# Group 1's weight halves on GpSimd, and the first softmax's output in two banks

## The chip, the cores and the metric

One Trainium2 chip, all eight cores. Each core runs the same program on one of eight batch rows, with nothing exchanged between the cores. The metric is the device time of the slowest core in microseconds.

The engines are TensorE (PE; its weight loads are listed as PEld), VectorE (DVE), ScalarE (ACT), GpSimd (POOL) and SyncE (SP, which issues most loads). They run their own instruction streams and meet at semaphores.

## The reference

For each batch row (128 tokens, 512 features, float32):

```python
w = adapters[adapter_id]                       # 512 x 512, one of 8
h = x @ w.T
x1 = x + attn1(h)                              # 32 query heads, 8 key heads, 16 wide, causal
o = attn2(x1)                                  # 32 query heads, 8 key heads, 128 wide, RMS norm and RoPE on q and k,
                                               # 512 cached keys from a page table plus the 128 new ones
y = x1 + o @ kernel + bias + lora(o)           # lora: two low-rank terms, one gated
```

`attn1` ends with `out = softmax(scores) @ v`, then `out @ wo`.

## The kernel before

**Two phases.** Phase 1 is the adapter, the first attention and the residual `x1`, kept transposed as `x1T`. Phase 2 runs the second attention in eight groups, one key head with its four query heads each, and ends with the feed-forward part.

**Split float32.** From group 1 on, a product in phase 2 is made from halves: an operand is rounded to float32r (the high half, by a copy) and the remainder is its low half (by a subtraction, high from raw). A weight of a group is 128x4x768 (queries, key and value side by side), cut in four pieces of 128x768, and each piece needs a high half (`wg_h`) and a low half (`wg_l`). Group 0 is projected unsplit. Before the change, group 1's halves were made by three engines: high halves by VectorE (pieces 0 and 2, line 569) and ScalarE (1 and 3, line 968), low halves by VectorE (0 and 2, `weight_low`, line 574) and GpSimd (1 and 3, `split_weight`, line 362). From group 2 on, GpSimd makes all low halves.

**Order.** There is no planner. Each engine's program is an order written out by hand, run in that order, with waits on semaphores; so an instruction that waits holds up all that stand behind it on its engine. The orders that matter here:

- VectorE, end of phase 1: row maxima of the first softmax (`max1`, 515), evictions of transposed probabilities (`pT1_out`, 522), `inverse1` (527 to 530: reciprocal of the row sums, spread to rows), `o1_norm` (537: the output divided), `x1T_sum` (542), `cached_kT_low(0)` (652), `x1T_low` (548), `weight_low(1, 0)`, the rotation of group 0's queries (`rotate_first`, 604 to 609) and key, `scale_k` (631), ..., `weight_low(1, 2)`, `factor_b_out` (563), then group 0's softmax: `max2` (662), `inverse2` (670), `norm2` (674) for four heads, and the low halves of the transposed probabilities (`pT2_low`, 681).
- GpSimd: the key gathers, one split, the value gathers (326; they wait for the keys), the Newton steps of the RMS norm (`newton`, 373 to 384), one split, then `split_v` and the pieces of group 2.
- TensorE: scores and transposes of the first softmax, `pv1` (1191: probabilities times v), `inv1T` (1119: reciprocals transposed), `out1T` (1209: output projection), `cached_kT(0)` (1322), `proj_first` (1264: group 0's projection), the factor sums, group 0's scores (`scores2`, 1357 to 1361), group 1's projection (`proj`, 1285 to 1289), the transposes of probabilities (`p2T`, 1376), `cached_kT(1)`, `pv` (1413).

**PSUM.** Eight banks of 128x512 float32, b0 to b7. Both halves (`half` 0 and 1, four of the eight key heads each) of the first attention's output lie in b3, each in 64 partitions, over all 512 columns (four query heads of 128 tokens). `pv` accumulates in b5, which holds the next group's key and value projection until VectorE has read it.

Of the kernel before, what the change touches and what calls it, by code (L numbers as in the profile page):

```python
# [15 lines left out]
D = 512  # L16
# [54 lines left out]
def build_program(nc, I, out):  # L71
    ctx = ExitStack()
    with ctx:
# [122 lines left out]
        def x1T_bank(half):  # L196
            return (b7, b2)[half][:, 0:D // 2]
# [9 lines left out]
        def high_ready(e, g, c):  # L207
            e.wait_ge(ev(HIGH_BY[c % 2]), C // 2 * (g - 1) + c // 2 + 1)


        VECTOR_LOWS = [(1, 0), (1, 2)]

        def pool_lows(g, chunks=C):

            return C * (g - 1) + chunks - sum((gv, c) < (g, chunks) for gv, c in VECTOR_LOWS)

# [4 lines left out]
        def low_ready(e, g, c):  # L221
            if (g, c) in VECTOR_LOWS:
                e.wait_ge(ev("dv_w_low"), VECTOR_LOWS.index((g, c)) + 1)
            else:
                e.wait_ge(ev("lo_w"), pool_lows(g, pool_order(g).index(c) + 1))
# [40 lines left out]
        def sync_program(e):  # L266
            def load_weight(g):
# [3 lines left out]
                if g > 2:  # L271
                    e.wait_ge(ev("lo_w"), pool_lows(g - 2))
                since(e, "dv_w_low", sum(gv == g - 2 for gv, c in VECTOR_LOWS) and
                      sum(gv <= g - 2 for gv, c in VECTOR_LOWS))
# [41 lines left out]
        def pool_program(e):  # L316
# [40 lines left out]

            def split_weight(g, c):
# [49 lines left out]
            split_weight(1, 1)  # L408
# [5 lines left out]
            split_weight(1, 3)  # L414
# [26 lines left out]
        def vector_program(e):  # L441
# [91 lines left out]
            def o1_norm(half):  # L533
                e.wait_ge(ev("pe_pv1"), KV1 // 2)
                e.wait_ge(ev("ac_invT"), half + 1)
                cols = slice(QCOLS // 2 * half, QCOLS // 2 * (half + 1))
                e.tensor_tensor(on[:, cols], b3[:, cols], invT[:, cols], ALU.mult).then_inc(ev("dv_on"), 1)
# [32 lines left out]

            def weight_low(g, c):
                raw, hi, lo = weight_piece(g, c)
                high_ready(e, g, c)
                e.tensor_tensor(lo, raw, f32(hi), ALU.subtract).then_inc(ev("dv_w_low"), 1)  # L574
# [159 lines left out]
            def first_group():  # L734
                probabilities(0)
                split_weight(2, 0)
                cached_kT_low(1)
                new_v_low(1)
                rope_k(1)
                pT2_low(0, 0)  # L740
# [57 lines left out]
            for n in range(STEPS):  # L798
# [4 lines left out]
                if n == 4:  # L803
                    split_weight(1, 0)
            inverse1()
            split_weight(1, 2)
# [8 lines left out]
            weight_low(1, 0)  # L815
# [12 lines left out]
            weight_low(1, 2)  # L828
# [10 lines left out]
        def scalar_program(e):  # L839
# [37 lines left out]
            def invT_out(half):  # L877
                e.wait_ge(ev("pe_invT"), half + 1)
                cols = slice(QCOLS // 2 * half, QCOLS // 2 * (half + 1))
                e.activation(invT[:, cols], (b2, b0)[half][:, 0:QCOLS // 2], ACT.Copy).then_inc(ev("ac_invT"), 1)  # L880
# [197 lines left out]
            for half in range(2):  # L1078
                invT_out(half)
            split_weight(1, 1)  # L1080
            split_weight(1, 3)
# [21 lines left out]
        def tensor_program(e):  # L1103
# [78 lines left out]
            def pv1(half, members=(0, 1)):  # L1182

                e.wait_ge(ev("dv_t1"), min(R1 * (half + 1), VECTOR_STEPS))
                since(e, "ac_t1", (STEPS - VECTOR_STEPS) * half)
                e.wait_ge(ev("ac_v"), 2)
                for a in members:
                    for pr in range(HH // 2):
                        at = 2 * HD1 * (HH // 2 * half + pr)
                        j = 2 * pr + a  # L1190
                        last = e.matmul(b3[at:at + 2 * HD1, :], v_pairs[:, HH * half + j, :], flat(pT[half][:, j, :, :]),
                                        start=(a == 0), stop=(a == 1))
                        if a == 1:
                            last.then_inc(ev("pe_pv1"), 1)

            def inv1T(half):
                e.wait_ge(ev("dv_inv_rows"), half + 1)
                transposes((b2, b0)[half], flat(inv_rows[:, :, :])[:, QCOLS // 2 * half:QCOLS // 2 * (half + 1)])\
                    .then_inc(ev("pe_invT"), 1)
# [382 lines left out]
            for half in range(2):  # L1582
                inv1T(half)
# [93 lines left out]
```

## Time and profile before

| | us |
|---|---|
| median of 3 runs | 207.56 (206.88 to 207.68) |
| the profiled execution, time | 208.1 |
| the profiled execution, span of its slowest core (core 1) | 206.3 |
| TensorE busy | 194.3 (94%) |
| VectorE busy | 148.1 (72%) |
| ScalarE busy | 119.3 (58%) |
| GpSimd busy | 102.8 (50%) |

The span goes from the first to the last instruction of a core. A busy TensorE is not one at its peak, since matmuls are pipelined. What counts is where it waits, and for whom.

### The profile page before, as it was taken

To read this page: it belongs to the slowest core of one execution; us is meant where nothing else is said; L and a number is where in the kernel's file an instruction comes from. 1 tells how busy PE (TensorE), PEld (TensorE's weight loads), DVE (VectorE), ACT (ScalarE), POOL (GpSimd) and SP (SyncE) were. 2 spreads that over 40 slices of the span, in tenths; PEclk is the share of its full clock that TensorE was granted. 3 is DMA by queue.
4 is the path that set the end of the run, shared out by engine and by line. 5 is a ranking of instruction groups with operands and counts; after the bars stand their busy time and mean duration, and the time that the engine had idled before them with its cause. 6 is when DMAs were issued, how large, how long until landed. Compare 5 with 4: busy or idle time off the path is not lost.

```text
span 206.3 us, 3544 instructions; the slowest of 8 cores (202.4 to 206.3 us)
## 1 busy us (share of the span) xinstructions
PE 194.3 (94%) x1105; PEld 154.2 (75%) x1105; DVE 148.1 (72%) x390; ACT 119.3 (58%) x354; POOL 102.8 (50%) x125
## 2 busy tenths in 40 slices
PE   7669999899787999999999999999999999999994
PEld 6568553497587688688779868877995887777993
DVE  1710699447975969968898799877879987777441
ACT  2220789625158568657856774795577479564500
POOL 4600600372504794697399179539908954670000
PEclk9979999999969999999999999999999999999999
DMA  5699999679999904451623715253200500310001
GB/s 105 181 211 348 311 342 342 211 253 302 306 300 351 319 33 133 173 203 46 262 70 137 250 55 205 91 218 95 108 0 3 203 0 0 130 79 0 3 0 51
DMA packets 6388, 33.19 MB, mean 161 GB/s; under 512 B 1345, under 2 KB 1857, under 8 KB 3810
## 3 DMA queue, kind: packets, MB, share of 16 engines
q1 hardware_dynamic: 4898, 27.72, 40.2%
q0 software_dynamic: 1472, 5.24, 8.4%
q8 instruction: 9, 0.15, 0.3%
q14 instruction: 9, 0.07, 0.1%
HBM read 32.70 MB, written 0.26 MB: 160 GB/s over the span
## 4 chain that ended last, share of the span: by engine, by line
PE 75%; ACT 7%; DVE 5%; issue 5%; DMA 4%; SPq 1%; POOL 1%; DVEq 0%; ACTq 0%; POOLq 0%
PE bank L1413 12%; PE pair L1429 10%; PE bank L1376 6%; ACT p L869 5%; DMA wa<-in_w_qkv 4%; PE pair L1357 4%; PE pair L1361 4%; PE pair L1358 4%; PE pair L1376 3%; PE bank L1285 3%; PE bank L1286 2%; PE bank L1289 2%; PE pair L1457 2%; PE bank L1397 2%; PE pair L1322 2%
## 5 line engine op out<-in xcount | busy, mean ns | idle before, releaser
L362 POOL TENSOR_TENSOR wg_l<-w_raw,wg_h 128x768 fp32r<-128x768 f32 x26 | 47.7, 1866 | 15.7 <-ACT wg_h L968 13.9
L974 ACT ACTIVATE prob<-prob,stats 128x640 f32<-128x640 f32 x32 | 26.6, 832 | 15.7 <-DVE stats L662 15.7
L662 DVE CUSTOM_DVE_ANT_0 prob<-pair,key_mask,stats 128x640 f32<-128x640 f32 x32 | 28.0, 877 | 7.1 <-PE pair L1361 7.1
L389 POOL TENSOR_TENSOR qk<-qk,qk_sin 128x512 f32<-128x512 f32 x7 | 8.9, 1278 | 28.3 <-DVE qk_sin L590 28.2
L1357 PE MATMUL pair<-KT_h,QT_h 128*128 128x320 f32 x64 | 21.3, 332 | 0.5 <-DVE QT_l L641 0.5
L1429 PE MATMUL pair<-wo_w,OT 128*128 128x512 f32 x48 | 21.6, 593 | 0.0
L1361 PE MATMUL pair<-KT_h,QT_l 128*128 128x320 f32 x64 | 20.3, 318 | 0.1
L1358 PE MATMUL pair<-KT_l,QT_h 128*128 128x320 f32 x64 | 20.4, 318 | 0.0
L982 ACT ACTIVATE PT_h<-bank 128x512 fp32r<-128x512 f32 x26 | 15.4, 597 | 5.4 <-PE bank L1376 5.4
L399 POOL TENSOR_TENSOR V_l<-v_raw,V_h 128x512 fp32r<-128x512 f32 x8 | 11.7, 1462 | 13.6 <-ACT V_h L962 13.6
L681 DVE TENSOR_TENSOR PT_l<-bank,PT_h 128x512 fp32r<-128x512 f32 x26 | 17.2, 679 | 1.8 <-ACT PT_h L982 1.8
L674 DVE TENSOR_SCALAR prob<-prob,stats 128x640 f32<-128x640 f32 (+2 forms) x33 | 18.2, 575 | 0.3
L1376 PE MATMUL bank<-consts,prob 128*128 128x128 f32 x104 | 15.4, 273 | 0.1
L1429 PEld LDWEIGHTS pair<-wo_w,OT 128*128 128x128 f32 x48 | 8.7, 190 | 8.6 <-issue 8.6
L1357 PEld LDWEIGHTS pair<-KT_h,QT_h 128*128 128x128 f32 x64 | 12.6, 197 | 2.3 <-DVE QT_l L641 1.0
L1376 PEld LDWEIGHTS bank<-consts,prob 128*128 128x128 f32 x104 | 12.4, 140 | 1.5 <-issue 0.3
L1358 PEld LDWEIGHTS pair<-KT_l,QT_h 128*128 128x128 f32 x64 | 12.6, 197 | 0.8 <-issue 0.2
L869 ACT ACTIVATE p<-p,nm 128x128 f32<-128x128 f32 x32 | 12.3, 388 | 1.0 <-DVE nm L515 0.6
L1361 PEld LDWEIGHTS pair<-KT_h,QT_l 128*128 128x128 f32 x64 | 12.6, 196 | 0.4 <-DVE QT_l L636 0.4
L1413 PE MATMUL bank<-PT_h,V_h 128*128 128x512 f32 x28 | 12.9, 459 | 0.0
L1285 PE MATMUL bank<-wg_h,xT_h 128*128 128x512 f32 x28 | 11.3, 402 | 1.5 <-DVE wg_l L574 1.5
L1413 PE MATMUL bank<-PT_l,V_h 128*128 128x512 f32 x28 | 11.2, 400 | 0.0
(229 smaller groups left out, 505.3 us busy)
## 6 DMA issues: line engine op xcount, KB each, us to landing
w_raw<-in_w_qkv SPq DMA_DIRECT2D x8, 1536.0 KB, 8.0
wo_w<-in_w_o SPq DMA_DIRECT2D x8, 1024.0 KB, 6.0
wa<-in_w_qkv SPq DMA_DIRECT2D x4, 384.0 KB, 8.2
la<-in_lora_a SPq DMA_DIRECT2D x1, 1024.0 KB
wo<-in_w_o SPq DMA_DIRECT2D x1, 1024.0 KB, 20.1
kern<-in_lora_b SPq DMA_DIRECT2D x1, 1024.0 KB
kern<-in_ffn_kernel SPq DMA_DIRECT2D x1, 1024.0 KB
xT<-in_x_t SPq DMA_DIRECT2D x1, 256.0 KB, 3.3
```

What stands on the lines that cost most here:

```text
L362: e.tensor_tensor(lo, raw, f32(hi), ALU.subtract).then_inc(ev("lo_w"), 1)
L662: e.tensor_tensor_reduce(out=prob[:, h, :].rearrange("p (a k) -> p a k", a=2), in0=pair[h % 2][:, :, 0:KEYS // 2], in1=key_mask[:, :].rear ...
L674: e.tensor_scalar(out=prob[:, h, keys], in0=prob[:, h, keys], scalar1=inv2[:, h:h + 1], scalar2=None, op0=ALU.mult).then_inc(ev("dv_norm"), 1)
L869: e.activation(p1[n % 3][:, j, :], p1[n % 3][:, j, :], ACT.Exp, bias=nm1[n % 3][:, j:j + 1], scale=-1.0, accum_out=sum1[:, r, h:h + 1]).th ...
L974: e.activation(prob[:, h, :], prob[:, h, :], ACT.Exp, bias=nm2[:, h:h + 1], scale=-1.0, accum_out=sum2[:, h:h + 1]).then_inc(ev("ac_exp2"), 1)
L1285: e.matmul(b4, xT_h[:, c, :], wg_h[w][:, c, 0:QC], start=(n == 0), stop=False)
L1357: e.matmul(o, QT_h[:, hc], KT_h[:, ks2], start=True, stop=False)
L1358: e.matmul(o, QT_h[:, hc], KT_l[:, ks2], start=False, stop=False)
L1361: last = e.matmul(o, QT_l[:, hc], KT_h[:, ks2], start=False, stop=True)
L1376: last = e.transpose(t[:, P * h:P * (h + 1)], prob[:, h, P * c:P * (c + 1)], ident)
L1413: last = e.matmul(b5, v, p, start=(c == 0 and m == 0), stop=(c == KC - 1 and m == 2))
L1429: last = e.matmul(wo2_bank(i), OT[:, P * h:P * (h + 1)], wo2_w[i % 2][:, h, :], start=(h == 0), stop=(h == R2 - 1))
```

## The change

Four edits:

- GpSimd makes all eight halves of group 1's weight, two pieces as soon as the weight has landed and two after VectorE's `inverse1`, all ahead of the value gathers. VectorE and ScalarE lose theirs, and `weight_low` is gone.
- The first attention's output is written to two banks by columns: query heads 0 and 1 in b3, 2 and 3 in b2. `pv1` of the second half and `o1_norm` work bank by bank, and the output projection takes query heads 0 and 1 first where it can. The reciprocals' transposes share b0 and are copied in one instruction, and the projection's second half goes to b6.
- `cached_kT(0)` moves between the two halves of `proj_first`.
- In group 0, `pT2_low(0, 0)` moves ahead of `new_v_low(1)` and `rope_k(1)`.

```diff
         def x1T_bank(half):
-            return (b7, b2)[half][:, 0:D // 2]
+            return (b7, b6)[half][:, 0:D // 2]
+
+        def o1_bank(part):
+            return (b3, b2)[part][:, 0:QCOLS // 2]
...
-        VECTOR_LOWS = [(1, 0), (1, 2)]
...
         def low_ready(e, g, c):
-            if (g, c) in VECTOR_LOWS:
-                e.wait_ge(ev("dv_w_low"), VECTOR_LOWS.index((g, c)) + 1)
-            else:
-                e.wait_ge(ev("lo_w"), pool_lows(g, pool_order(g).index(c) + 1))
+            e.wait_ge(ev("lo_w"), pool_lows(g, pool_order(g).index(c) + 1))
...
                 if g > 2:
                     e.wait_ge(ev("lo_w"), pool_lows(g - 2))
-                since(e, "dv_w_low", sum(gv == g - 2 for gv, c in VECTOR_LOWS) and
-                      sum(gv <= g - 2 for gv, c in VECTOR_LOWS))
...
+            def split_first_weight(c):
+                raw, hi, lo = weight_piece(1, c)
+                weight_loaded(e, 1)
+                link(e.tensor_copy(hi, raw), "w1_high")
+                e.tensor_tensor(lo, raw, f32(hi), ALU.subtract).then_inc(ev("lo_w"), 1)
...
             gather_keys()
-            split_weight(1, 1)
+            for c in range(C // 2):
+                split_first_weight(c)
+            e.wait_ge(ev("dv_inv_rows"), 2)
+            for c in range(C // 2, C):
+                split_first_weight(c)
             e.wait_ge(ev("ld_k"), 16 * C)
             gather_values(range(C))
             phase1_done(e)
             newton(0, KEY)
             newton(0, QUERIES)
-            split_weight(1, 3)
             split_v(0)
...
             def o1_norm(half):
-                e.wait_ge(ev("pe_pv1"), KV1 // 2)
-                e.wait_ge(ev("ac_invT"), half + 1)
+                e.wait_ge(ev("pe_pv1"), 1 + half + 1)
+                e.wait_ge(ev("ac_invT"), 1)
                 cols = slice(QCOLS // 2 * half, QCOLS // 2 * (half + 1))
-                e.tensor_tensor(on[:, cols], b3[:, cols], invT[:, cols], ALU.mult).then_inc(ev("dv_on"), 1)
+                e.tensor_tensor(on[:, cols], o1_bank(half), invT[:, cols], ALU.mult).then_inc(ev("dv_on"), 1)
...
-            def weight_low(g, c):
-                raw, hi, lo = weight_piece(g, c)
-                high_ready(e, g, c)
-                e.tensor_tensor(lo, raw, f32(hi), ALU.subtract).then_inc(ev("dv_w_low"), 1)
...
                 cached_kT_low(1)
+                pT2_low(0, 0)
                 new_v_low(1)
                 rope_k(1)
-                pT2_low(0, 0)
                 pT2_low(0, 1)
...
-                if n == 4:
-                    split_weight(1, 0)
             inverse1()
-            split_weight(1, 2)
...
-            weight_low(1, 0)
...
-            weight_low(1, 2)
             factor_b_out()
...
-            def invT_out(half):
-                e.wait_ge(ev("pe_invT"), half + 1)
-                cols = slice(QCOLS // 2 * half, QCOLS // 2 * (half + 1))
-                e.activation(invT[:, cols], (b2, b0)[half][:, 0:QCOLS // 2], ACT.Copy).then_inc(ev("ac_invT"), 1)
+            def invT_out():
+                e.wait_ge(ev("pe_invT"), 1)
+                e.activation(invT[:, :], b0, ACT.Copy).then_inc(ev("ac_invT"), 1)
...
-            for half in range(2):
-                invT_out(half)
-            split_weight(1, 1)
-            split_weight(1, 3)
+            invT_out()
...
-            def pv1(half, members=(0, 1)):
+            def pv1(half, members=(0, 1), parts=range(2)):
 
-                e.wait_ge(ev("dv_t1"), min(R1 * (half + 1), VECTOR_STEPS))
-                since(e, "ac_t1", (STEPS - VECTOR_STEPS) * half)
+                steps = R1 * half + R1 // 2 * (parts[-1] + 1)
+                e.wait_ge(ev("dv_t1"), min(steps, VECTOR_STEPS))
+                since(e, "ac_t1", steps - VECTOR_STEPS)
                 e.wait_ge(ev("ac_v"), 2)
                 for a in members:
                     for pr in range(HH // 2):
                         at = 2 * HD1 * (HH // 2 * half + pr)
                         j = 2 * pr + a
-                        last = e.matmul(b3[at:at + 2 * HD1, :], v_pairs[:, HH * half + j, :], flat(pT[half][:, j, :, :]),
-                                        start=(a == 0), stop=(a == 1))
-                        if a == 1:
-                            last.then_inc(ev("pe_pv1"), 1)
...
+                        for part in parts:
+                            last = e.matmul(o1_bank(part)[at:at + 2 * HD1, :], v_pairs[:, HH * half + j, :],
+                                            flat(pT[half][:, j, R1 // 2 * part:R1 // 2 * (part + 1), :]),
+                                            start=(a == 0), stop=(a == 1))
+                    if a == 1:
+                        last.then_inc(ev("pe_pv1"), 1)
...
-                e.wait_ge(ev("ac_invT"), 2)
-                for o in range(C):
+                for o, members in ((0, (0, 1)), (2, (0, 1)), (0, (2, 3)), (1, range(R1)), (2, (2, 3)), (3, range(R1))):
                     half, at = divmod(P * o, D // 2)
-                    for r in range(R1):
+                    for r in members:
...
                         if half == 1:
                             last.then_inc(ev(done), 1)
+                    if half == 0:
+                        cached_kT(0)
...
-            for half in range(2):
-                inv1T(half)
-            pv1(1)
+            inv1T()
+            for part in range(2):
+                pv1(1, parts=(part,))
             out1T()
-            cached_kT(0)
             proj_first()
```

## Rows read from the trace of the kernel before

**Rows 1.** Spans and granted TensorE clock of the cores:

```profile
core 0: 205.4 us, clock 0.983
core 1: 206.3 us, clock 0.983
```

**Rows 2.** The page's slices of 5.16 us each: granted clock in tenths, rate of DMA:

```profile
PEclk9979999999969999999999999999999999999999
...
GB/s 105 181 211 348 311 342 342 211 253 302 306 300 351 319 33 133 173 203 46 262 70 137 250 55 205 91 218 95 108 0 3 203 0 0 130 79 0 3 0 51
```

**Rows 3.** Chain of waits, core 1, 35 to 58 us: start, length, what:

```profile
53.04 2.59 DVE wg_l L574
```

**Rows 4.** Timeline of VectorE, core 1: start, length, instruction [idle before, releaser]:

```profile
36.01 0.35 DVE L527 RECIPROCAL inv<-sum 128x32 f32<-128x32 f32 x1 [0.49 <-ACT p L869]
...
46.22 0.95 DVE L574 TENSOR_TENSOR wg_l<-w_raw,wg_h 128x768 fp32r<-128x768 f32 x1
48.55 0.43 DVE L604 TENSOR_TENSOR qk<-bank,tabs 128x256 f32<-128x256 f32 x1 [1.38 <-PE bank L1264]
...
50.66 0.29 DVE L631 TENSOR_TENSOR qk<-qk,stats 128x128 f32<-128x128 f32 x1
...
55.55 0.68 DVE L563 COPY x<-bank 128x512 f32<-128x512 f32 x1
56.15 0.87 DVE L662 CUSTOM_DVE_ANT_0 prob<-pair,key_mask,stats 128x640 f32<-128x640 f32 x1
...
67.26 1.27 DVE L681 TENSOR_TENSOR PT_l<-bank,PT_h 128x512 fp32r<-128x512 f32 x2
```

**Rows 5.** Timeline of GpSimd, core 1:

```profile
0.84 0.55 POOL L347 IOTA acc<- 128x512 f32 x1 [0.41 <-POOLq L1670]
...
38.69 1.81 POOL L362 TENSOR_TENSOR wg_l<-w_raw,wg_h 128x768 fp32r<-128x768 f32 x1 [13.89 <-ACT wg_h L968]
41.46 0.95 POOL L326 DMA_INDIRECT v_raw<-in_v_rows,rows  x1 [0.96 <-DMA k_raw<-in_k_rows,rows]
...
45.09 0.94 POOL L326 DMA_INDIRECT v_raw<-in_v_rows,rows  x1 [0.27 <-issue]
48.23 0.19 POOL L373 TENSOR_SCALAR stats<-stats 128x1 f32<-128x1 f32 x1 [2.20 <-ACT sq_junk L919]
...
49.64 0.19 POOL L380 TENSOR_TENSOR stats<-stats 128x1 f32<-128x1 f32 x1
...
52.87 1.94 POOL L362 TENSOR_TENSOR wg_l<-w_raw,wg_h 128x768 fp32r<-128x768 f32 x1
```

**Rows 6.** Timeline of TensorE, core 1:

```profile
39.95 2.02 PE L1209 MATMUL bank<-on,wo 128*128 128x128 f32 x16 [0.62 <-DVE on L537]
...
55.68 0.50 PE L1285 MATMUL bank<-wg_h,xT_h 128*128 128x512 f32 x1 [1.47 <-DVE wg_l L574]
...
57.42 0.64 PE L1357 MATMUL pair<-KT_h,QT_h 128*128 128x320 f32 x1 [0.54 <-DVE QT_l L641]
...
64.79 0.60 PE L1322 MATMUL pair<-consts,k_raw 128*128 128x128 f32 x4
...
66.90 0.59 PE L1248 MATMUL pair<-x,consts 128*32 128x256 f32 x2 [1.07 <-DVE KT_l L652]
67.42 0.50 PE L1413 MATMUL bank<-PT_h,V_h 128*128 128x512 f32 x1
```

**Rows 7.** SyncE's timeline and the landing of wo1, core 1:

```profile
13.46 0.66 SPq L292 DMA_DIRECT2D wo<-in_w_o  x1
...
DMA to landing us min/median/max: 20.1/20.1/20.1
```

**Rows 8.** All of line 681's instructions from one bank: ns min/median/max, first and last start:

```profile
L681 DVE TENSOR_TENSOR PT_l<-bank,PT_h x26: 674/678/694, 67.3 to 191.4; 128x512 fp32r<-128x512 f32 x26
```

**Rows 9.** Timeline of TensorE, core 0:

```profile
57.83 0.41 PE L1357 MATMUL pair<-KT_h,QT_h 128*128 128x320 f32 x1 [0.54 <-DVE QT_l L641]
...
63.81 0.60 PE L1322 MATMUL pair<-consts,k_raw 128*128 128x128 f32 x4
```

More of the change, by code:

```diff
@@ L207, in high_ready @@
         def high_ready(e, g, c):
-            e.wait_ge(ev(HIGH_BY[c % 2]), C // 2 * (g - 1) + c // 2 + 1)
-        VECTOR_LOWS = [(1, 0), (1, 2)]
+            e.wait_ge(ev(HIGH_BY[c % 2]), C // 2 * (g - 2) + c // 2 + 1)
         def pool_lows(g, chunks=C):
-            return C * (g - 1) + chunks - sum((gv, c) < (g, chunks) for gv, c in VECTOR_LOWS)
+            return C * (g - 1) + chunks
         def pool_order(g):
@@ L1190, in pv1, with inv1T @@
                         j = 2 * pr + a
-                        last = e.matmul(b3[at:at + 2 * HD1, :], v_pairs[:, HH * half + j, :], flat(pT[half][:, j, :, :]),
-                                        start=(a == 0), stop=(a == 1))
-                        if a == 1:
-                            last.then_inc(ev("pe_pv1"), 1)
[L1196 to L1199, printed above, removed]
+                        for part in parts:
[4 more added lines that the diff above has]
+                        last.then_inc(ev("pe_pv1"), 1)
+            def inv1T():
+                for half in range(2):
+                    cols = slice(QCOLS // 2 * half, QCOLS // 2 * (half + 1))
+                    e.wait_ge(ev("dv_inv_rows"), half + 1)
+                    last = transposes(b0[:, cols], flat(inv_rows[:, :, :])[:, cols])
+                last.then_inc(ev("pe_invT"), 1)
             def out1T():
                 e.wait_ge(ev("ld_wo1"), 16)
-                e.wait_ge(ev("ac_invT"), 2)
-                for o in range(C):
+                for o, members in ((0, (0, 1)), (2, (0, 1)), (0, (2, 3)), (1, range(R1)), (2, (2, 3)), (3, range(R1))):
                     half, at = divmod(P * o, D // 2)
-                    for r in range(R1):
+                    for r in members:
                         e.wait_ge(ev("dv_on"), 2 * r // R1 + 1)
@@ L1317, in cached_kT @@
                     e.wait_ge(ev("ld_k"), 16 * C)
-                    e.wait_ge(ev("ac_invT"), 2)
+                    e.wait_ge(ev("ac_invT"), 1)
                 else:
```

## The prediction

> **What bounds the kernel now.** First the cores: the slowest, core 1, spans 206.3 us, core 0 spans 205.4 [rows 1]. The profiled execution took 208.1 us, so 1.8 us lie outside the span. Next the page's slices: TensorE has work nearly everywhere after the first 40 us, and its granted clock falls once, in the slice from 56.7 us [rows 2]. So a gain has to come from a stretch where TensorE waits. The chain of waits names the largest piece of such a stretch: the VectorE instruction of line 574 at 53.04 us, 2.59 us long [rows 3]. That is `weight_low(1, 2)`, one of the four low halves of group 1's weights. VectorE's timeline shows its twin, with the same shape, in 0.95 us [rows 4]. The difference is on GpSimd's timeline: `split_weight(1, 3)` began at 52.87 us, 0.17 us earlier, and took 1.94 us [rows 5]. VectorE's instruction ended at 55.63, 0.82 us after GpSimd's. It stood still until then.
>
> TensorE's timeline shows who pays: it stops for 1.47 us at 55.68 and for 0.54 us at 57.42 [rows 6]. The score matmuls of heads 2 and 3 wait for the row maxima (`max2`), and the first of these starts only at 56.15 [rows 4], behind line 574 and the 0.6 us copy `factor_b_out` in VectorE's order. All eight cores have this stop, from 1.45 to 1.47 us; I read it core by core, one row stands.
>
> Ahead of that lies the front. TensorE waits 0.62 us for the division `o1_norm` before the output projection [rows 6], because both halves of the attention output share bank b3 and the division waits for the last accumulation.
>
> **The change, part by part.**
>
> *The low halves leave VectorE.* The one at 46.22 (0.95 us) is worth nothing: VectorE idles 1.38 us behind it before line 604 [rows 4]. The one at 53.04 is worth its whole 2.59 us. What comes next is `factor_b_out`, whose matmuls are done, then `max2`; its scale is ready when the last Newton instruction ends on GpSimd, just ahead of the 52.87 row [rows 5], so at most a tenth of a microsecond remains of a second wait. The first `max2` then begins at 56.15 - 2.59 = 53.56 before any gain in front.
>
> *The high halves leave VectorE and ScalarE.* ScalarE's two ran with idle time behind them, VectorE's beside an exponential chain that it waits for. Nothing.
>
> *GpSimd does all eight pieces.* A low half there takes 1.81 us alone [rows 5]. A copy of 128x768 on GpSimd is in no row. From below: the index fill, which reads nothing, takes 0.55 us for 512 columns, so 0.8 us for 768. From above: the two-operand row, 1.81 us. I take 1.0 us, nearer the fill, since a copy reads one operand and two cost 1.81. With two links of about 0.1 us, a pair is 3.0 us. The first two pairs need w_raw[1]. The next load in its queue, the 1 MB of wo1, was issued at 13.46 and landed 20.1 us later, at 33.6 [rows 7]. At the 342 GB/s of these slices [rows 2], less about 100 for the 2 MB of keys that land in the same 20 us, 1 MB takes 4.3 us: w_raw[1] lands near 29.2 (30.5 if wo1 had the whole rate, 27.5 if it had half). The two pairs run from 29.2 to 35.2, and `inverse1` begins at 36.01 [rows 4]: hidden by 0.8 us. The other two pairs wait for `inverse1` and run from 36.9 to 42.9. Behind them in GpSimd's queue stand the four value gathers (41.46 to 46.04 before, now 42.9 to 47.8) and the Newton steps (1.6 us from 48.23, one wait of 0.3 us among them [rows 5]). The key's steps would end at 49.5, and `scale_k` wants them at 50.66 [rows 4], or 50.35 with the gain in front: hidden. The values are read above 60 us, the rest of their 2 MB needs some 6 us behind the last gather: hidden by several microseconds. SyncE waits for one semaphore less before the load of group 3's weights, so that starts earlier behind loads already queued: nothing.
>
> What of VectorE runs beside GpSimd meanwhile? The maxima of the first softmax, with one operand in PSUM and one in SBUF. The nearest row is line 681, of the same kind, which runs beside GpSimd's splits all through the later groups: 674 to 694 ns in 26 instances [rows 8]. Nothing. By the Trainium skill (SBUF — State Buffer, Who interferes with whom), a VectorE instruction with two SBUF inputs, or in a two-port mode, and a GpSimd one that reads SBUF shut each other out, the second waiting to the end; the stop at 53.04 agrees, and by that rule too the maxima go free.
>
> *Two banks.* Part 0 of the output (b3) is done about halfway through the second pv1, so its division (0.4 us) is over before TensorE is free. The projection follows pv1 directly: minus 0.6 us, plus 0.15 us, my estimate for eight more small instructions. TensorE is ahead by 0.45 us. `cached_kT(0)` costs the same 0.44 us in its new place, but its evictions now come 2 us later and crowd VectorE: KT_l and both x1T_low end near 48.25, so the rotation of line 604 starts there and not at 48.55 [rows 4]. VectorE's queue is ahead by 0.3 us; that counts. Bounds: 0 to 0.6.
>
> *The moved `pT2_low(0, 0)`.* It now stands ahead of `new_v_low(1)` and `rope_k(1)`. The first `pv` waits for these two, since it overwrites bank b5. It began at 67.42, right behind the factor sums, and TensorE is full from there to the next group; the moved instruction is one of two that take 1.27 us [rows 4], so `pv` starts 0.6 us later: a loss of 0.6, bounds 0 and 0.6. TensorE's pause there grows from 1.07 [rows 6] to 1.7 us.
>
> *The sum.* Core 0, whose clock held: 0.3 + 2.6 - 0.6 = 2.3 us gained, 205.4 to 203.1. Core 1 also had the low clock. From the first score matmul of head 2 to `cached_kT(1)` it took 57.42 to 64.79, 7.4 us, core 0 57.83 to 63.81, 6.0 us [rows 6, 9]. The 1.4 us of difference go too if the stop before it goes: 3.7 us, 206.3 to 202.6. From the next group on each load and wait follows the matmuls, so the shift stays to the end. The slowest is then core 0 with 203.1, and with 1.8 us outside the span I predict **204.9 us**, against 208.1 of this execution and 207.56, the median of the runs. A change within 0.5% (206.5 to 208.6) is about what a measurement of this kernel cannot tell from none.
>
> **Rivals.**
>
> *GpSimd is too slow (the one that ends slower).* With a copy of c us the first two pairs end at 29.2 + 2(c + 2.02). What passes 36.0 holds up `inverse1`, whose small copies from SBUF to SBUF can be shut out as line 574 was: 2c - 2.76. The Newton steps for the key end 2c - 3.16 too late for `scale_k`. Both lie on the path: loss 4c - 5.92. At c = 1.81, the two-operand row, that is 1.3 us and 206.2 us in all. From c = 2.15 nothing is gained over 207.56, from 2.4 it is slower by over 0.5%. For it: no row has such a copy, and w_raw[1] may land later, up to 30.5. Against it: one operand should not cost more than two. The Trainium skill (Perfetto Trace Analysis, Optimizing Scalar/DVE Operations) says that moving work between GpSimd and VectorE might not help, as they share an SBUF read port; here that would act through `inverse1`, with the time just given. Its page GPSIMD Engine Reference (Engine selection) calls one-input work there roughly line-rate, by which the copy would be an estimated 0.7 us and the sum the same.
>
> *The clock falls elsewhere.* TensorE's pause in front of the factor sums and the first `pv` grows to 1.7 us. Before it was 1.07 us and the clock held there; the fall at 57 us followed pauses of 1.47 and 0.54 us, on three of eight cores. If the slowest core falls, 1.4 us go back: 206.3 us.
>
> *The values or group 2's weights land late.* They are needed near 60.5 us on the new schedule, and all are queued between 41 and 51 us; the rate of [rows 2] moves them by 58. If I err by 3 us, 207.9 us: no change.
>
> *More is gained.* If the moved `pT2_low` costs nothing and TensorE's 0.45 counts, 204.1 us; with a luckier front 203.4.
>
> **Chances.** The forecast, with sizes off by a few tenths, 0.58 (204.2 to 205.8); more gained 0.08; GpSimd too slow 0.17, of it 0.09 below 206.5, 0.04 up to 208.6, 0.04 above; clock 0.12, half of it below 206.5; late loads 0.05, of it 0.03 within 0.5% and 0.02 above. Faster 0.58 + 0.08 + 0.09 + 0.06 = 0.81, the same 0.04 + 0.06 + 0.03 = 0.13, slower 0.06. The range reaches from 203.4, the lower end of the gains, to 206.6, past the low clock and a copy that costs as much as two operands.
>
> **What would show it.** Right: no line 574 and no stop over 0.3 us between 53 and 57 us; the first `max2` near 53.3; GpSimd's second pair done by 35.5, its last gather by 48; the division's first half ahead of the end of pv1; a pause of some 1.7 us before the first `pv`. Wrong: copies on GpSimd over 1.8 us, a long `inverse1`, `scale_k` waiting for GpSimd, a low clock in the slice from 56 to 67 us, or a span whose lead at `cached_kT(1)` is lost by the end.

## The result and the profile after

The changed kernel takes 205.35 us in the median (203.47 to 207.25, 19 runs), the kernel before 207.38 beside it on the same chip. The ratio is 0.9894, with a 95% interval from 0.987 to 0.9918: about 1.1% faster, and inside the predicted range. Every ratio here leaves out the executions in which one die or both ran in a slower state. The profiled execution took 205.92 us. Its cores lie 4.3 us apart:

```profile
core 0: 200.3 us, clock 1.000
core 1: 202.5 us, clock 0.982
...
core 3: 202.8 us, clock 0.991
...
core 6: 204.1 us, clock 0.983
core 7: 199.8 us, clock 1.000
```

Core 6 is the one to explain. First VectorE's timeline of it, the answer to [rows 4]:

```profile
34.94 0.35 DVE L531 RECIPROCAL inv<-sum 128x32 f32<-128x32 f32 x1 [0.77 <-ACT p L863]
...
37.37 0.42 DVE L541 TENSOR_TENSOR on<-pair,invT 128x256 f32<-128x256 f32 x1 [1.54 <-PE pair L1183]
...
46.93 0.42 DVE L603 TENSOR_TENSOR qk<-bank,tabs 128x256 f32<-128x256 f32 x1
...
51.84 0.88 DVE L661 CUSTOM_DVE_ANT_0 prob<-pair,key_mask,stats 128x640 f32<-128x640 f32 x1
...
57.50 0.55 DVE L673 TENSOR_SCALAR prob<-prob,stats 128x640 f32<-128x640 f32 x1
60.58 1.59 DVE L573 CAST wg_h<-w_raw 128x768 fp32r<-128x768 f32 x1 [2.52 <-DMA w_raw<-in_w_qkv]
62.09 0.68 DVE L651 TENSOR_TENSOR KT_l<-pair,KT_h 128x512 fp32r<-128x512 f32 x1
```

The stop is gone: the first `max2` comes 16.90 us after the reciprocal, where before it came 20.14 after it [rows 4]. In its place, one stretch later, VectorE stands still. The cast of line 573, the first piece of **group 2's** weights, waits until 60.58 for its load, and `cached_kT_low(1)` (line 651) is queued behind it. TensorE shows who pays, on core 6 and, below the dots, on core 0, where the load came almost in time:

```profile
38.12 3.84 PE L1203 MATMUL bank<-on,wo 128*128 128x128 f32 x32
...
62.92 0.59 PE L1242 MATMUL pair<-x,consts 128*32 128x256 f32 x2 [2.77 <-DVE KT_l L651]
64.02 0.70 PE L1409 MATMUL bank<-PT_h,V_h 128*128 128x512 f32 x1 [0.51 <-DVE qk_sin L621]
...
60.69 0.59 PE L1242 MATMUL pair<-x,consts 128*32 128x256 f32 x2 [1.07 <-DVE KT_l L651]
61.79 0.50 PE L1409 MATMUL bank<-PT_h,V_h 128*128 128x512 f32 x1 [0.51 <-DVE qk_sin L621]
```

The output projection now runs through without the 0.62 us wait of [rows 6]. The pause ahead of the factor sums is 1.07 us on five cores, as before, and 1.50, 2.15 and 2.77 us on cores 1, 3 and 6: the three slowest. After core 6's pause the granted clock was half (1.2 instead of 2.4 GHz) from 64.1 to 67.5 us, as the longer products of line 1409 show. In the chain of waits the load itself is now the longest piece of this stretch (start, length, what):

```profile
48.90 0.20 POOL stats L374
49.11 0.02 issue
49.12 11.43 DMA w_raw<-in_w_qkv
60.55 0.02 issue
60.58 0.03 DVE wg_h L573
```

GpSimd on core 6, for [rows 5]; the last row is ScalarE's high half of the values on core 3:

```profile
28.66 0.82 POOL L356 CAST wg_h<-w_raw 128x768 fp32r<-128x768 f32 x1 [4.29 <-DMA w_raw<-in_w_qkv]
29.56 1.83 POOL L357 TENSOR_TENSOR wg_l<-w_raw,wg_h 128x768 fp32r<-128x768 f32 x1
...
35.89 0.82 POOL L356 CAST wg_h<-w_raw 128x768 fp32r<-128x768 f32 x1 [1.83 <-DVE inv_rows L534]
...
41.98 0.97 POOL L321 DMA_INDIRECT v_raw<-in_v_rows,rows  x1 [0.71 <-DMA k_raw<-in_k_rows,rows]
...
60.49 1.26 POOL L400 TENSOR_TENSOR V_l<-v_raw,V_h 128x512 fp32r<-128x512 f32 x1 [9.50 <-ACT V_h L955]
...
61.15 0.63 ACT L955 ACTIVATE V_h<-v_raw 128x512 fp32r<-128x512 f32 x1 [1.70 <-DMA v_raw<-in_v_rows,rows]
```

A one-operand copy takes 0.82 us, and all eight pieces are done by 41.3 there. The gathered values are late on two cores (3 and 6). On core 6, GpSimd's split of the values starts 0.09 us ahead of VectorE's cast, which then takes 1.59 us instead of 0.56.

VectorE's wait alone does not set the price. Its rows on core 4, then one each of cores 1 and 3:

```profile
58.93 0.56 DVE L573 CAST wg_h<-w_raw 128x768 fp32r<-128x768 f32 x1 [0.94 <-DMA w_raw<-in_w_qkv]
60.31 0.69 DVE L651 TENSOR_TENSOR KT_l<-pair,KT_h 128x512 fp32r<-128x512 f32 x1 [0.83 <-ACT KT_h L935]
...
60.73 1.35 DVE L573 CAST wg_h<-w_raw 128x768 fp32r<-128x768 f32 x1 [1.48 <-DMA w_raw<-in_w_qkv]
...
62.30 0.69 DVE L651 TENSOR_TENSOR KT_l<-pair,KT_h 128x512 fp32r<-128x512 f32 x1 [0.40 <-ACT KT_h L935]
```

On core 4 the wait of 0.94 us costs nothing, for VectorE waits 0.83 us more for ScalarE's `KT_h` afterwards: it had some 1.77 us to spare (0.44 + 1.32 on core 0, 0.96 + 0.81 on core 5). So the longer pauses have three different causes. Core 1's wait of 1.48 us fits into that, and its extra 0.43 us of pause comes with the cast of 1.35 instead of 0.56 us. On core 3 `KT_h` is late, behind ScalarE's 1.70 us for the values. On core 6 the late weights explain some 0.75 of the extra 1.70 us and the slowed cast the other 1.0.

**One way to keep the books.** Each core's span falls into three parts: up to the reciprocal of the first softmax, from there to the first factor sum, and from there to the end. The first part differs from core to core in every kernel (32.7 to 36.4 us before, 33.9 to 36.1 after), in part with low clock in the first 25 us. The other two are so steady that hundredths count. "Second part free" is its value on cores where no load lengthens it and the clock does not fall.

| kernel | ratio, 95% interval | second part free | second part, mean of 8 | third part, clock held | pause ahead of the factor sums |
|---|---|---|---|---|---|
| before | 1 | 29.5 | 30.06 | 139.3 to 139.5 | 1.07 |
| changed | 0.9894 (0.987 to 0.9918) | 26.27 | 26.71 | 139.6 to 139.7 | 1.06 to 2.77 |
| banks alone | 1.0007 (0.9971 to 1.0043) | 29.62 | 29.79 | 139.3 to 139.6 | 1.07 |
| weights alone | 0.9902 (0.9865 to 0.9939) | 27.0 | 27.32 | 139.4 to 139.8 | 1.06 to 2.17 |
| low half back | 0.9975 (0.9935 to 1.0015) | 26.27 | 26.84 | 139.5 to 139.7 | 1.07 to 2.46 |
| later loads held | 0.9879 (0.9827 to 0.9932) | 26.26 | 26.56 | 139.6 to 139.8 | 1.06 to 1.98 |
| changed, again | 0.9908 (0.9872 to 0.9944) | 26.26 | 26.54 | 139.6 to 139.7 | 1.07 to 2.31 |
| cast late | 0.9898 (0.9866 to 0.993) | 26.27 | 26.41 | 140.5 to 140.6 | 1.07 to 1.65 |
| loads early | 1.0127 (1.0084 to 1.0171) | none | 30.12 | none | 2.61 to 6.34 |
| three in one | 1.0151 (1.0107 to 1.0194) | none | 30.17 | 140.0 | 3.14 to 8.03 |
| values early | 0.9968 (0.9927 to 1.0009) | none | 27.99 | 139.6 to 139.7 | 1.07 |
| values between | 1.0001 (0.9971 to 1.0031) | 26.25 | 29.47 | 139.6 to 139.7 | 1.07 |
| weights early | 0.9972 (0.994 to 1.0004) | 26.27 | 26.57 | 139.7 to 140.0 | 1.07 to 1.86 |
| factors first | 0.9858 (0.9808 to 0.9908) | 26.27 | 26.64 | 139.6 to 139.8 | 1.07 |

So the change takes 3.2 us out of the second part (29.5 to 26.27) and puts 0.25 into the third. Over all executions, a core whose clock held throughout spans 200.30 us on average after (37 such cores) and 203.0 to 203.5 before, in four other series: 2.7 to 3.2 us gained. The metric gained 2.0; the slowest core counts, and on some cores the late loads now lengthen the second part and bring the clock down.

### The profile page after: what moved, and what is told of

It is laid out like the page before. It is cut to its first block, busy times and chain, and to the rows that moved or that the text cites. A ratio compares the mean times of both kernels' runs of the same rounds, so it can differ in the third digit from the quotient of the medians.

```text
span 204.1 us, 3576 instructions; the slowest of 8 cores (199.8 to 204.1 us)
## 1 busy us (share of the span) xinstructions
PE 193.2 (95%) x1121; PEld 155.0 (76%) x1121; DVE 144.9 (71%) x386; ACT 117.5 (58%) x351; POOL 109.8 (54%) x131
## 4 chain that ended last, share of the span: by engine, by line
PE 76%; DMA 13%; ACT 5%; DVE 2%; issue 2%; POOL 1%; SPq 0%; ACTq 0%
PE bank L1409 12%; PE pair L1425 10%; DMA w_raw<-in_w_qkv 6%; PE bank L1372 5%; ACT p L863 5%; PE pair L1357 4%; DMA wa<-in_w_qkv 4%; PE pair L1353 4%; PE pair L1354 4%; PE pair L1372 3%; PE bank L1281 3%; PE bank L1282 3%; PE bank L1285 3%; DMA lw<-in_adapters,rows 2%; PE bank L1203 2%; PE pair L1453 2%
## 5 line engine op out<-in xcount | busy, mean ns | idle before, releaser
L363 POOL TENSOR_TENSOR wg_l<-w_raw,wg_h 128x768 fp32r<-128x768 f32 x24 | 43.9, 1863 | 3.8 <-DVE wg_h L573 2.9
L1353 PE MATMUL pair<-KT_h,QT_h 128*128 128x320 f32 x64 | 20.4, 319 | 0.0
L1354 PE MATMUL pair<-KT_l,QT_h 128*128 128x320 f32 x64 | 19.8, 309 | 0.0
L1372 PE MATMUL bank<-consts,prob 128*128 128x128 f32 x104 | 15.9, 279 | 0.1
L1372 PEld LDWEIGHTS bank<-consts,prob 128*128 128x128 f32 x104 | 12.9, 145 | 1.9 <-issue 0.7
L1353 PEld LDWEIGHTS pair<-KT_h,QT_h 128*128 128x128 f32 x64 | 12.0, 188 | 1.4 <-issue 0.4
L1354 PEld LDWEIGHTS pair<-KT_l,QT_h 128*128 128x128 f32 x64 | 12.0, 188 | 0.8 <-issue 0.2
L1357 PEld LDWEIGHTS pair<-KT_h,QT_l 128*128 128x128 f32 x64 | 12.0, 188 | 0.4 <-DVE QT_l L635 0.4
L1409 PE MATMUL bank<-PT_h,V_l 128*128 128x512 f32 x28 | 11.5, 412 | 0.0
## 6 DMA issues: line engine op xcount, KB each, us to landing
la<-in_lora_a SPq DMA_DIRECT2D x1, 1024.0 KB, 11.4
```

Source lines behind the costliest of these rows:

```text
L1353: e.matmul(o, QT_h[:, hc], KT_h[:, ks2], start=True, stop=False)
L1354: e.matmul(o, QT_h[:, hc], KT_l[:, ks2], start=False, stop=False)
L1357: last = e.matmul(o, QT_l[:, hc], KT_h[:, ks2], start=False, stop=True)
L1372: last = e.transpose(t[:, P * h:P * (h + 1)], prob[:, h, P * c:P * (c + 1)], ident)
L1409: last = e.matmul(b5, v, p, start=(c == 0 and m == 0), stop=(c == KC - 1 and m == 2))
```

## The experiments

**Which half of the change carries the gain.** Banks alone keeps the kernel before and adds the two banks, the new order of the output projection and the moved `cached_kT(0)`; weights alone keeps it and gives GpSimd all eight pieces:

```
 # banks alone
-            return (b7, b2)[half][:, 0:D // 2]
+            return (b7, b6)[half][:, 0:D // 2]
...
+                    if half == 0:
+                        cached_kT(0)
 # weights alone
-            split_weight(1, 1)
+            for c in range(C // 2):
+                split_first_weight(c)
...
-            weight_low(1, 2)
```

> The first kernel with the second bank for the first softmax's output, the early division and output projection and the moved transposes of the cached keys alone; group 1's halves and the first low half of the second softmax's probabilities stay where they were. Theory A (the forecast's sum): the 2.59 us stop on VectorE's line of the low half stays, for GpSimd still makes that split behind the gathers; only the 0.3 us of VectorE's shorter queue is gained: ratio to the kernel before 0.997 to 1.0, some 206.9 to 207.4 us against 207.4. Rival B (the banks carry the gain): a ratio near 0.99, as with the whole change, and the first maximum of the second softmax some 3 us earlier.

> The first kernel with all halves of group 1's weights on GpSimd alone; the banks, the order of the output projection and the low half of the probabilities stay. Theory A: the stop of 2.59 us goes, the first maximum of the second softmax comes 2.4 to 2.9 us earlier, the late loads of group 2's weights take part of it back on the slowest cores: ratio 0.985 to 0.993 (204.4 to 206 us against 207.4). It lacks the 0.51 us pause ahead of the first products with the values, so the gap before them is under 0.2 us. Rival B (the banks carry the gain): ratio 0.997 to 1.0.

Theory A held. Banks alone: no difference. VectorE and, below the dots, TensorE of its core 0:

```profile
47.76 0.95 DVE L577 TENSOR_TENSOR wg_l<-w_raw,wg_h 128x768 fp32r<-128x768 f32 x1
...
49.41 0.42 DVE L612 TENSOR_TENSOR qk<-qk,qk_sin 128x256 f32<-128x256 f32 x1
...
52.93 2.58 DVE L577 TENSOR_TENSOR wg_l<-w_raw,wg_h 128x768 fp32r<-128x768 f32 x1
...
49.89 0.44 PE L1317 MATMUL pair<-consts,qk 128*128 128x128 f32 x2 [0.67 <-DVE qk L612]
```

The stop of 2.58 us is still there. What TensorE gains in front, it loses at line 1317, 0.67 us on all eight cores, waiting for a rotation that stands behind the *first* low half on VectorE. Weights alone brings the second part from 29.5 to 27.0: 2.5 us, for a stop that the chain of waits prices at 2.59 [rows 3]. The banks are then worth the other 0.73 us of the second part (27.0 to 26.27), which they do not bring without the weights. TensorE issues the last product of group 0's projection 12.26 us behind the reciprocal with the banks and 12.99 without, on every core, so this is its lead in full. In the time of the whole kernel it does not show: the ratio of the weights alone, 0.9902, cannot be told from that of the changed kernel.

**Is the pause before the first products the price of the moved low half?**

```
-                pT2_low(0, 0)
                 new_v_low(1)
                 rope_k(1)
+                pT2_low(0, 0)
```

> The changed kernel with the first low half of the second softmax's probabilities behind the rotation of key member 1 again, as in the kernel before. If the 0.51 us that TensorE stands ahead of the first products with the values on all eight cores is the price of that move and lies on the path: the pause falls under 0.2 us and the time by 0.3 to 0.5 us (some 204.9 us, ratio to the kernel before 0.987 against 0.9894 for the whole change). Rival: the low half is then late for the products themselves, so that the pause returns at the same place behind VectorE's low half, and the time stays (205.3 us, ratio 0.989 to 0.990).

The pause went, the time did not. TensorE on core 6:

```profile
60.71 0.59 PE L1242 MATMUL pair<-x,consts 128*32 128x256 f32 x2 [1.07 <-DVE KT_l L651]
61.23 0.50 PE L1409 MATMUL bank<-PT_h,V_h 128*128 128x512 f32 x1
...
67.94 0.41 PE L1357 MATMUL pair<-KT_h,QT_l 128*128 128x320 f32 x1 [0.15 <-DVE QT_l L635]
```

The third part stays at 139.5 to 139.7 us where the clock held: most of that pause is no cost. The rival has that right, but not its mechanism, for the pause does not return at its place. TensorE reaches line 1357 0.46 us sooner behind the first factor sum (7.23 on core 6, 7.69 on core 4 of the changed kernel), and by the next group's cached keys little or nothing of it is left (16.19 to 16.32 us on cores 3 and 6, 16.30 there). The ratio of 0.9975 is worse than that of the changed kernel. The profiled execution points elsewhere than at the moved step: six of eight cores waited 1.39 to 3.25 us for group 2's weights, four reached the reciprocal only between 36.4 and 38.9 us, and the clock fell on two. That the other executions were slow for the same reasons is not shown.

**What makes group 2's weights late: loads behind them, loads ahead of them, or their own issue?** Three kernels move SyncE's loads:

```
 # later loads held
             load_weight(2)
+            e.wait_ge(ev("ld_w0"), 32)
             load_output_weight(0)
 # loads early
-            e.wait_ge(ev("po_nr_x"), 2)
-            load_weight(2)
             load_output_weight(0)
+            load_weight(2)
 # weights early
-            e.wait_ge(ev("po_nr_x"), 2)
             load_weight(2)
```

> The changed kernel with one wait more on SyncE: the load of the first output weights of the second half and all loads behind it are issued only when group 2's weights have landed. Theory A (the slowest cores stand 1.5 to 2.8 us ahead of the sums of the factors because group 2's weights and the value gathers land late, beside other loads): group 2's weights land in under 8 us of issue instead of 11.4 on the slowest core, VectorE's idle time ahead of its cast of them falls under 0.3 us on every core, TensorE's pause ahead of the sums of the factors is 1.0 to 1.2 us on every core, the slowest span falls by 1 to 2 us, to some 202 to 203, and the time to 203.5 to 204.5 us (ratio 0.981 to 0.986). Rival B (the later loads do not slow these, or are needed soon themselves): waits as before, or the output weights are now waited for; 205.3 us or more (ratio 0.989 or above).

> The changed kernel with two loads moved up on SyncE's queue: the first output weights of the second half go out right behind the second factors, in the stretch around 41 to 44 us in which the transfers rest, and group 2's weights no longer wait for GpSimd's second Newton iteration (49.1 us on the slowest core) but only for the last reader of their buffer (47.4). Theory A: group 2's weights land before VectorE comes to them on all cores, from the reciprocal to the first sum 26.2 to 26.4 us on every core, slowest core 0.5 to 1.5 us earlier, ratio 0.980 to 0.987. Rival B: the early megabyte delays the gathered values by as much, ScalarE's high halves of the values (or GpSimd) wait 1 to 3 us, and the time stays or grows: ratio 0.989 or above.

> The second of the two moves of the run with the early loads alone: group 2's weights are issued without the wait for GpSimd's second Newton iteration, when their buffer is free (47.4 instead of 49.1 us on the slowest core); the output weights stay behind them. That run lost 5 us; this one tells whose loss it was. Theory A': the megabyte of output weights issued ahead (at 42 us, into the gathers) cost it; then this run lands group 2's weights 1 to 1.5 us earlier and the values not over 0.5 us later, ratio 0.984 to 0.990. Rival B': the weights themselves, started earlier, push the values back; then ScalarE's high half of the values waits 1 to 3 us on every core and the ratio is 0.995 or above.

Held back, the load still takes 8.9 to 10.9 us (9.1 to 11.4 in the changed kernel; 9.96 against 10.07 in the mean of eight cores), and the waits stay: my theory that the loads *behind* it slow it is not borne out. A megabyte *ahead* of it, in the kernel with the early loads, does the reverse of what I hoped. The chain of waits of the early loads' core 4, then its TensorE:

```profile
45.90 19.19 DMA v_raw<-in_v_rows,rows
65.09 0.02 issue
65.11 0.02 ACT V_h L954
...
67.09 1.03 PE L1241 MATMUL pair<-x,consts 128*32 128x256 f32 x2 [6.34 <-DVE KT_l L650]
```

The last gather of the values takes 19.2 us (14.0 on core 6 of the changed kernel), ScalarE stands 2.2 to 5.9 us for them on every core with `cached_kT_high(1)` behind it, and the factor sums at half clock (1.03 us instead of 0.59) follow: rival B, 1.3% slower. The weights' own earlier issue alone does a little of the same: VectorE's wait for the weights is 0.8 to 2.2 us on seven cores, ScalarE's for the values 0.45 to 1.41 on five, where it was two. The ratio of 0.9972 is rival B's, and the waits lie between the two expectations. The two loads share what the transfers move: with the weights early, which of them is last changes, but not when the last one lands (24.3 us behind the reciprocal in the mean of eight cores, as in the changed kernel). By the Trainium skill (DMA: Bandwidth & Descriptors, Queues, rings and completion order) a DMA engine takes packets in turn from the queues that have work and takes up those of one queue in order; the held-back run (what stands behind in the same queue did not matter) and the early loads (the values lost to what was put into the other queue) agree.

**Can the waiting instruction step aside?** The cast moves behind the low halves of the first probabilities, GpSimd's pair of it behind the query rotation of member 1; a second kernel (three in one) adds the early loads and puts the low half back:

```
                 probabilities(0)
-                split_weight(2, 0)
                 cached_kT_low(1)
...
+                split_weight(2, 0)
```

> The changed kernel once more, unaltered, on the chip of the next three, as their yardstick. Theory A says that every core's span is made of three parts: the reciprocal of the first softmax (between 33.9 and 36.2 us, set by the first stage), from there to the first sum of the factors (26.27 us where VectorE does not stand for group 2's weights, up to 1.7 more where it does), and from there to the end (139.65 us at full clock). So again: the first two parts 26.2 to 28 us apart from core to core, the third 139.6 to 139.7; ratio to the kernel before 0.985 to 0.993.

> The changed kernel with the first piece of group 2's weights cast later: on VectorE behind the low halves of the first probabilities of the second softmax, on GpSimd its pair behind the query rotation of member 1, so that no engine stands for group 2's weights ahead of the cached keys. Theory A: from the reciprocal to the first sum of the factors 26.3 us or less on every core (25.7 if the pause of 1.07 us was the cast's 0.56 us as well), wherever the load lands, and the slowest core 0.5 to 1.5 us earlier: ratio 0.980 to 0.987. Rival B: the piece is then late for group 2's projection, the last part grows from 139.65 us by 0.5 or more and the time stays, ratio 0.988 or above.

> The changed kernel with the later cast, the earlier loads and the low half of the probabilities back behind the rotation, all three at once. Theory A: the first part unchanged, the second 25.2 to 25.8 us on every core, the third 139.4 to 139.6: 1.0 to 1.5 us less than the changed kernel on a core that does not wait, up to 2.5 on those that do; ratio 0.977 to 0.984. Rival B (one of these waits only moves down the line): ratio 0.987 or above, with the third part above 139.9 us.

The unaltered repeat agrees with the changed kernel to the hundredth: 26.25 to 26.27 us on the five cores where the pause stays at 1.07, and on core 0, which waits longest, a pause of 2.31 us and a third part of 141.00 with the clock low. With the cast late the second part keeps its 26.27 us, so the floor of 1.07 us in the pause is not the cast. The two longer pauses left (1.52 and 1.65 us, cores 2 and 5) stand behind ScalarE's 1.09 and 1.19 us for the values. And TensorE meets the late piece in the next group instead (core 1):

```profile
58.82 0.59 PE L1241 MATMUL pair<-x,consts 128*32 128x256 f32 x2 [1.07 <-DVE KT_l L650]
...
72.62 0.50 PE L1280 MATMUL bank<-wg_h,xT_h 128*128 128x512 f32 x1 [0.36 <-POOL wg_l L363]
```

The third part grows by 0.85 us, some 0.5 of it in such waits at line 1280 (0.12 and 0.36 on core 1), and the ratio is that of the changed kernel: rival B. Three in one is the early loads once more, 1.5% slower.

**Moving transfers into the stretch where they rest.** On core 0 of the changed kernel the transfers moved 80 GB/s from 38 to 42 us and 284 to 342 from 42 to 60. The values can go earlier, as GpSimd stands 1.6 to 2.8 us for `inverse1` ahead of its second two pairs (cores 0, 3 and 6); both runs also drop the wait of the gathers for the keys:

```
 # values early
+            gather_values(range(C))
             e.wait_ge(ev("dv_inv_rows"), 2)
             for c in range(C // 2, C):
                 split_first_weight(c)
-            e.wait_ge(ev("ld_k"), 16 * C)
-            gather_values(range(C))
 # values between
-            for c in range(C // 2, C):
-                split_first_weight(c)
-            e.wait_ge(ev("ld_k"), 16 * C)
+            split_first_weight(2)
             gather_values(range(C))
+            split_first_weight(3)
 # factors first: values between, and on SyncE
             load_weight(0)
-            e.wait_ge(ev("ld_k"), 16 * C)
             e.dma_start(lb[:, :, :], I["lora_b"])
```

> The changed kernel with GpSimd's four gathers of the values moved ahead of its second two pairs of group 1's weights, and without their wait for the keys: they start near 34 us, in the time in which GpSimd stood for the first softmax (1.6 to 2.8 us), instead of near 42, and fill the stretch around 41 to 44 us in which the transfers rest. Theory A (values and group 2's weights share the transfers from 42 to 60 us and one of them is late): group 2's weights land 2 to 4 us earlier, no idle time over 0.3 us ahead of VectorE's cast of them, from the reciprocal to the first sum 26.3 us on every core, slowest core 0.4 to 1 us earlier; ratio 0.983 to 0.988. Rival B: the values slow the keys, TensorE stands for the cached keys near 44 us or for the later pairs of group 1 near 51, and the time grows: ratio above 0.992.

> As the run with the early values, but with the four gathers between the third and the fourth pair, so near 38.5 us, when most of the keys have landed. Theory A: three to four microseconds earlier than in the changed kernel, so half to all of the gain of the early values, without their risk for the keys: ratio 0.984 to 0.989. Rival B: keys late, or the fourth pair late for TensorE near 52 us: ratio above 0.992.

Half of theory A held: VectorE waits for group 2's weights on none of the eight cores in either run, and the pause ahead of the factor sums is 1.07 us everywhere. But a third load is now last. The chain of waits and TensorE, values between, core 0:

```profile
41.39 10.87 DMA kern<-in_lora_b
52.26 0.04 issue
52.30 1.06 PE bank L1234 x8
...
52.30 1.06 PE L1234 MATMUL bank<-kern,gate_diag 128*32 128x512 f32 x8 [3.48 <-DMA kern<-in_lora_b]
```

The second factors, issued only when the keys have landed, now share the transfers with the values (10.9 us to landing; 6.8 on core 6 of the changed kernel), and TensorE stands up to 3.5 us for them (0.4 to 1.6 in values early). With values between, the clock then fell on the six cores with pauses of 1.9 us and more, which adds to their second part. In values early five cores also lose 0.2 to 1.5 us ahead of group 0's projection, at waits that no run here explains. Both ratios are rival B's, though neither rival as I wrote it names these loads; the mechanism, one load late for another, is the same. This named the last experiment:

> The run with the values between the third and the fourth pair, and with the load of the second factors issued without its wait for the keys, so right behind the first projection's weights on SyncE's queue: those two earlier runs had removed VectorE's wait for group 2's weights on every core and lost 0.4 to 3.5 us to the second factors, which were then issued behind the values. Theory A (what lands last in the crowd sets the time, and the stretch from 38 to 42 us, with 39 to 121 GB/s on core 0 of the changed kernel, has room for a megabyte): TensorE's wait for the second factors goes, from the reciprocal to the first sum of the factors 26.2 to 26.5 us on every core, mean span of the cores at or under 201.0 us, ratio 0.982 to 0.987. Rival B: the keys, the output weights or the first projection's weights now land late and TensorE or VectorE stands for one of these: second part over 27 us on most cores, ratio above 0.992.

The ratio is 0.9858, and the median 204.06 us (203.21 to 205.28, 6 runs) against 207.41 beside it. Its cores now lie within 1.5 us of each other, and the largest wait of TensorE ahead of the pause at the factor sums is for the keys (core 2, then VectorE's cast there, without a wait):

```profile
core 0: 201.1 us, clock 1.000
...
core 2: 201.6 us, clock 0.992
...
core 4: 201.7 us, clock 0.992
...
core 7: 200.2 us, clock 1.000
...
45.06 0.66 PE L1316 MATMUL pair<-consts,k_raw 128*128 128x128 f32 x4 [0.96 <-DMA k_raw<-in_k_rows,rows]
...
58.70 0.56 DVE L571 CAST wg_h<-w_raw 128x768 fp32r<-128x768 f32 x1
```

Transfers on core 0 move 318 GB/s from 38 to 42 us. The waits for group 2's weights and for the second factors are gone on all cores, as theory A has it; but the second part is 26.27 to 27.45 us, not 26.2 to 26.5, since the keys pay for some of it. Beside the changed kernel it is 1.3 us faster in the medians, from different series with overlapping intervals: likely better, not shown to be.

## Why the prediction was right, and where it was wrong

- *The stop is worth its whole 2.59 us*: 2.5 us with the weights alone, so shown but for a tenth. No stop over 0.3 us is left between 53 and 57 us, and the first `max2` is 3.24 us nearer to the reciprocal.
- *A copy on GpSimd costs 1.0 us*: 0.82, close to the lower bound taken from the index fill. The loaded weights were there at 28.7 on core 6 (29.2 forecast), the second pair ended at 34.1, before the reciprocal at 34.94. The rival of a too slow GpSimd is out.
- *The two banks bring 0.3 us (0 to 0.6)*: 0.73 of the second part, above the bound. The term was undersized twice: TensorE's lead was 0.73 and not 0.45 us, and I counted only VectorE's 0.3. With the first low half gone too, TensorE's lead counts in full; the prediction had called that half worth nothing. It was, in the old order only: banks alone, TensorE waits for a rotation right behind it.
- *The moved low half costs 0.6 us*: TensorE's pause came, 0.51 us on all cores, but its price was oversized. The third part grew by 0.25 us, and putting the step back returned some 0.1. By the same reading "TensorE is full from there to the next group" was too strong.
- *The low clock at 57 us goes with the stop (1.4 us on core 1)*: so it did. Before, the second part was 30.9 to 31.1 us on the three cores with the fall and 29.5 on the others; after, and with the weights alone, the clock held through it on all eight, while banks alone kept the fall on one.
- *The sum on a core that neither waits nor loses clock*: 3.2 - 0.25 = 3.0 us, against 2.3 predicted; in the repeat beside the kernel before, on one chip, cores whose clock held span 200.33 us against 203.37.
- **The step that failed:** "The values are read above 60 us …: hidden by several microseconds", and with it the late loads as a rival of chance 0.05. ScalarE is ready for the values from 57.4 us on, and VectorE for group 2's weights between 57.0 and 59.3, not near 60.5; the weights landed between 57.2 and 61.3, not by 58. What I left unread was the margin. Before, group 2's weights landed 1.1 us (core 2) to 4.3 us (core 1) ahead of VectorE's cast. On core 2 the load was issued at 50.00; its time to landing and VectorE's cast:

```profile
w_raw<-in_w_qkv SPq DMA_DIRECT2D x1, 1536.0 KB, 10.1
...
61.23 0.55 DVE L569 CAST wg_h<-w_raw 128x768 fp32r<-128x768 f32 x1
```

  The cast's turn moved 3.2 us nearer to the reciprocal, the load's issue only 0.86 (from 15.04 us behind it to 14.18, cores 2 and 4), and it took no less time to land (10.1 us in the mean of eight cores, 9.2 before): the margin was used up. The rate was read from the best slices as well: from 48 to 54 us core 6 moved 282 GB/s. The runs that made the values later (1.3% slower) or earlier (no wait left for them or for group 2's weights) show this mechanism from both sides. That the late load would also let VectorE's cast meet a GpSimd subtraction, 1.0 us on core 6, is in no term of the forecast.
- *The clock falls elsewhere*: it did, on core 6, after a pause lengthened by the late load and the slowed cast, not by the moved low half as argued.

The forecast of 204.9 us came within 0.5 us of the 205.35 measured because a larger gain on the undisturbed cores and the unforeseen waits on the slowest nearly cancelled; that it came so close is luck.

What stays open: why cores differ by up to 2 us in when the same load lands, and the low clock of the first 25 us, which sets the first part in every kernel. No run here addressed them.

## What to carry to other kernels

When a stall is removed, the first reader of every load behind it comes nearer by up to the whole gain: read the margin of each load (landing against first reader, core by core) before calling it hidden, and with it how long the reader may wait before anyone else does. In a crowded stretch of transfers, moving one load only chooses which one is late; what helps is to move bytes into a stretch where the transfers rest, and to look again for the next one in line. And an edit can be worth nothing alone and something beside another: price an instruction in the order that the other edit leaves.

## What the runs showed of the hardware

- VectorE's cast of 128x768 took 0.56 us alone and 1.59 us when a GpSimd subtraction of two SBUF operands had begun 0.09 us before it. By the Trainium skill (SBUF — State Buffer, Who interferes with whom) a cast can run in a two-port mode, and then the one of the two engines that starts first shuts the other out to its end. The two rows of core 6 agree: the subtraction ended at 61.75 us and the cast 0.42 us later. They met because late loads released both, the values by way of ScalarE and the weights.
- TensorE's granted clock held after every pause of 1.07 us ahead of the factor sums, and fell to half (1.2 GHz) on all cores of the early loads (pauses of 2.6 to 6.3 us). Between, the length of the pause does not decide it: it fell after 1.52, 1.65, 2.02, 2.31 and 2.77 us and held after 1.66, 1.98, 2.15, 2.17 and 2.46, and on one core of three in one after 3.54. With pauses under 3 us a fall there came with a third part 1.1 to 1.5 us longer (141.18 and 141.00 against 139.65 in the changed kernel), a second price on a late load.
